# Eight-core conditional residual block: the depthwise convolution as products with diagonal matrices, silu as one function, the gate applied in channel order

## The chip, the cores and the metric

The kernel runs on all 8 cores of one Trainium2 chip. Each core has 16 of the 128 sequences and all the weights; the cores exchange nothing. The metric is device time in microseconds (us) of the slowest core. Engines: PE is TensorE (products; PEld its weight loads), DVE is VectorE, ACT is ScalarE, POOL is GpSimd, SP issues the DMAs. PE writes to eight PSUM banks, from which DVE and ACT read.

## What is computed

Two residual layers, here without the parts that play no role:

```python
# layer 0, x: (128, 64, 256), d_inner = 512, d_state = 16
xr, gate = split(x @ W_in.T, 2)
xr = xr + t_emb[:, None, :]
xc = silu(depthwise_conv(xr, W_conv, 4 taps, causal) + b_conv)
xn = layernorm(xc) * ln_g + ln_b
Bm, Cm, dt = split(xn @ W_xproj.T, 3)
Ad = 1 + tanh(dt @ W_dt.T + b_dt) * 0.01 * A        # A = -tanh(A_log)
Bd = Bm * minimum(norm(xn), 1)
h = clip(h * Ad + Bd * xn, -10, 10)                  # scan over 64 times
y = Cm . h + D * xn
x = x + y * silu(gate) @ W_out.T
# layer 1: modulated attention, 16 heads of 16 channels, styles from cond
x = x + attention(normalised(x * s1)) @ W_w.T + v @ W_u.T
```

## The kernel before

A core's 16 sequences are two halves of 8; each half has 4 tiles of 16 times, so that a tile `n` (0 to 7) is 128 tokens (16 times x 8 sequences). All layouts are 128 partitions by 512: channels on partitions in four blocks of 128 (channel order), or tokens on partitions (token order). Everything is fp32, except where bf16 is named.

A tile goes through these helpers. `project_in` (PE, L457, 8 products of 128x128) gives xr in channel order, `add_style` (DVE, L1084) adds the condition. The convolution: `take_tap` (ACT, L743) or `tap` (DVE, L1097 and L1100) multiply a shifted window by one tap's column, four instructions a tap; `add_taps` (L274) and `convolve` (L279) add the four, on POOL or DVE. `tanh` (ACT, L752) and `silu` (DVE, L1108) make xc = cv * (1 + tanh(cv/2)), twice silu. `transpose_xc` (PE, L465) turns it to token order, `stats_front` (DVE, L1114), `root_front` (POOL), `bias_front`, `normalise` (ACT, L759), `gain` and `shift` (L261, L268) give xn. The scan's inputs are made from xn in two ways. `first_part`, `first_rest`, `second_part` and `third_part` split it into three bf16 parts, which SP stores to DRAM (L375) and loads again in another order (L385). `project_bc` (L473), `take_bc`, `norm`, `scale_b`, `widen_bc`, `turn_bc` (PE, L481), `take_bc3`, `decay`, `decays`, `split_b`, `lay_b` (POOL, L965), `weights` (PE, L491) and `take_weights` (ACT, L813) make the small matrices.

`spread(n, i)` (PE, L504) writes the inputs of two steps of the scan to two of three PSUM banks `ps_u`; `scan(n, t)` (DVE, L1194, 128 of them) adds one and clips. PE may write a bank only when the scan three steps earlier is done. `read_out` (PE, L515) sums over the states into `ps_y`, `add_skip` (DVE, L1202) adds D * xn and gives `yd`. The gate: `project_gate` (PE, L524, 2 products with 512 columns, token order), `tanh_gate` (ACT, L820), `silu_gate` (DVE, L1208), `gate` (L307, POOL or DVE) gives `yg`, `transpose_yg` (PE, L532) and `take_ygT` (ACT, L826, with the factor 0.5) bring it to channel order, `project_out` (PE, L541) and `residual` (DVE, L1213) end the layer.

The second layer follows by tile (`style`, `transpose_xm`, `stats_style`, `transpose_z`, `project_qk` L567, `project_v` L577) and then by pair `i` (0 to 7) of sequences: `block_keys` (L326), `scores` (PE, L589), `subtract_max` (DVE, L1231 and L1235), `exp` (ACT, L862), `transpose_p` (L605), `block_values`, `transpose_v`, `weigh_v` (L615), `divide`, `transpose_o`, `project_wu` (L635), `demodulate_out` (L1254), `join`, `final`, `store_out`. Pairs 4 to 7 need all tiles up to 7.

`keep_busy(n, k)` (PE, L645) issues k bf16 products of 512 columns into `ps_y` whose result is never read; I call them fillers.

The order of the work on each engine is a list of calls written out in the code, one list per engine, and each engine runs its list in turn. Each helper waits on semaphores for what it reads. The table `BANKS` says which PSUM bank each product of each tile takes; `claim` makes PE wait until the last reader of that bank is done.

## Time and profile before

| | |
|---|---|
| median of 3 runs | 290.89 us (288.45 to 290.94) |
| profiled execution, its own time | 289.05 us |
| its span on the slowest core | 287.3 us |
| spans of the eight cores | 281.2 to 287.3 us |
| busy PE, DVE, POOL, ACT | 262.1, 225.7, 136.0, 132.7 us |
| first scan begins, last scan ends | 60.0 us, 229.4 us |

The span runs from the first to the last instruction of a core; the time of a run has some 1.75 us around it. PE's busy time is modelled at the ends of products, so that short waits can be hidden in it. A granted clock of 1.00 is 2.4 GHz, of 0.50 1.2 GHz.

### The profile page before, as it was taken

The numbers are of one execution on the slowest core, as the hardware profiler recorded it, in microseconds if no ns is written. First come the engines' busy times: TensorE is split into PE (matmuls) and PEld (weight loads), VectorE is DVE, ScalarE is ACT, GpSimd is POOL, SyncE is SP. The second block draws the span as 40 slices with busy tenths as digits, with TensorE's granted clock in tenths as the row PEclk, the third lists the DMA queues.
The fourth block names the chain that finished last, engine by engine and source line by source line (L and its number), as shares of the span: only waits on it lengthen the run. The fifth ranks groups of instructions, "written<-read, shape, count | busy, mean of one in ns | idle before, by whom it ended". The sixth has DMA issues, their size and how long they took to land.

```text
span 287.3 us, 6314 instructions; the slowest of 8 cores (281.2 to 287.3 us)
## 1 busy us (share of the span) xinstructions
PE 262.1 (91%) x2086; PEld 166.3 (58%) x2086; DVE 225.7 (79%) x417; ACT 132.7 (46%) x330; POOL 136.0 (47%) x179
## 2 busy tenths in 40 slices
PE   0859989999979989989889999999999999999993
PEld 0859785566324425425325556368578468987882
DVE  5473887879989988978898877988887877468753
ACT  0462998384864234815133232242134267446820
POOL 4023259967766457695363463553262501193021
PEclk9968979999999999999999999999999999999999
DMA  5886028621060171441341502510000000000011
GB/s 96 163 215 217 2 65 118 132 37 39 1 111 21 37 110 39 70 60 39 76 74 37 99 14 55 82 31 2 0 3 0 2 0 2 21 22 22 1 51 43
DMA packets 18576, 15.84 MB, mean 55 GB/s; under 512 B 5984, under 2 KB 17376, under 8 KB 18416
## 3 DMA queue, kind: packets, MB, share of 16 engines
q1 hardware_dynamic: 18544, 15.44, 26.9%
q8 instruction: 17, 0.28, 0.4%
q14 instruction: 15, 0.12, 0.2%
HBM read 11.24 MB, written 4.19 MB: 54 GB/s over the span
## 4 chain that ended last, share of the span: by engine, by line
PE 78%; ACT 5%; DVE 4%; DMA 4%; issue 4%; SPq 2%; POOL 1%; DVEq 0%; ACTq 0%; POOLq 0%
PE ps_y L645 13%; PE ps_y L515 11%; PE ps_u L504 7%; PE ps L524 5%; PE ps L567 5%; PE ps L457 4%; DMA x_all<-xT_dram 4%; PE ps L541 4%; PE ps L635 3%; DVE g L1194 2%; PE ps L615 2%; PE ps L577 2%; PE ps L473 2%; ACT taps L743 2%; PE ps L481 2%
## 5 line engine op out<-in xcount | busy, mean ns | idle before, releaser
L1194 DVE CUSTOM_DVE_ANT_0 g<-ps_u,g,hi 128x512 f32<-128x512 f32 x126 | 101.6, 807 | 15.1 <-PE ps_u L504 7.4
L645 PE MATMUL ps_y<-ident_bf 128*128 128x512 bf16 x214 | 52.5, 380 | 0.2 <-DVE yd L1202 0.2
L515 PE MATMUL ps_y<-g,cms 128*32 128x512 f32 x256 | 33.1, 603 | 0.3 <-DVE g L1194 0.3
L645 PEld LDWEIGHTS ps_y<-ident_bf 128*128 128x128 bf16 x214 | 19.6, 100 | 23.3 <-issue 4.4
L457 PE MATMUL ps<-x_all,WinT 128*128 128x128 f32 x128 | 21.7, 344 | 11.6 <-DMA WinT<-WinT_dram 8.3
L504 PE MATMUL ps_u<-xs,Wb 64*128 64x512 bf16 x128 | 27.4, 386 | 3.7 <-DVE g L1194 3.4
L743 ACT ACTIVATE taps<-xr,cols 128x128 f32<-128x128 f32 x80 | 25.0, 389 | 7.6 <-DVE xr L1084 6.9
L457 PEld LDWEIGHTS ps<-x_all,WinT 128*128 128x128 f32 x128 | 20.7, 256 | 12.1 <-issue 8.7
L274 POOL TENSOR_TENSOR cv<-cv,taps 128x512 f32<-128x512 f32 x8 | 10.7, 1338 | 27.2 <-DVE cv L1097 13.4
L504 PEld LDWEIGHTS ps_u<-xs,Wb 64*128 64x128 bf16 x128 | 6.8, 92 | 28.4 <-issue 20.2
L326 POOL TENSOR_TENSOR room<-qk_all,head_scale 128x512 f32<-128x512 f32 x16 | 16.6, 1057 | 13.4 <-PE ps L589 9.9
L524 PE MATMUL ps<-WinT,x_all 128*128 128x512 f32 x32 | 15.7, 612 | 0.0
L965 POOL TENSOR_TENSOR b_rows<-b_terms,cols 128x768 bf16<-128x768 bf16 x8 | 12.4, 1549 | 4.4 <-PE ps L491 4.1
L541 PE MATMUL ps<-ygT,WoutT 128*128 128x128 f32 x112 | 14.2, 280 | 0.3 <-ACT ygT L826 0.3
L541 PEld LDWEIGHTS ps<-ygT,WoutT 128*128 128x128 f32 x112 | 13.0, 191 | 2.1 <-issue 2.1
L935 POOL TENSOR_TENSOR rsC<-veC,half_pow 128x1 f32<-128x1 f32 x8 | 4.4, 548 | 20.7 <-DVE veC L1122 16.2
L813 ACT ACTIVATE Wb<-ps 128x512 bf16<-128x512 f32 x16 | 9.4, 595 | 10.3 <-PE ps L491 10.2
L567 PE MATMUL ps<-zT,L1T 128*128 128x128 f32 x112 | 14.1, 279 | 0.0
L567 PEld LDWEIGHTS ps<-zT,L1T 128*128 128x128 f32 x112 | 13.1, 192 | 1.1 <-issue 1.1
L343 POOL TENSOR_TENSOR room<-f,x_all 128x256 f32<-128x256 f32 x4 | 3.4, 851 | 21.7 <-DVE f L337 21.7
L862 ACT ACTIVATE room<-room 128x512 f32<-128x512 f32 x16 | 10.0, 630 | 6.5 <-DVE room L1235 6.2
L766 ACT ACTIVATE parts<-xn 128x512 bf16<-128x512 f32 x8 | 5.0, 624 | 14.6 <-POOL xn L268 10.1
(212 smaller groups left out, 534.7 us busy)
## 6 DMA issues: line engine op xcount, KB each, us to landing
xn_parts<-parts SPq DMA_DIRECT2D x24, 128.0 KB, 2.3
xs<-xn_parts SPq DMA_DIRECT2D x16, 192.0 KB
xs<-xn_parts SPq DMA_DIRECT2D x16, 128.0 KB
L1T<-L1T_dram SPq DMA_DIRECT2D x1, 1280.0 KB, 14.8
WinT<-WinT_dram SPq DMA_DIRECT2D x2, 512.0 KB, 11.0
xs<-xn_parts SPq DMA_DIRECT2D x16, 64.0 KB
out_dram<-room SPq DMA_DIRECT2D x8, 128.0 KB, 2.2
WoutT<-WoutT_dram SPq DMA_DIRECT2D x1, 512.0 KB, 15.0
```

The lines of the kernel that those rows point to most:

```text
L274: e.tensor_tensor(acc, acc, taps[:, 2 * h], ALU.add).then_inc(s[f"half{h}"], 1)
L326: ins = e.tensor_tensor(kbd[:, i % 2, :, c, :].rearrange("p h (b t) -> p h b t", b=2), k_all[:, c, 2 * i:2 * i + 2, :].unsqueeze(1).to_bro ...
L457: mm = pe.matmul(ps[:, m * P:(m + 1) * P], WinT[:, k, m * P:(m + 1) * P], x_of(n)[:, k, :], start=(k == 0), stop=(k == KC - 1))
L504: pe.matmul(ps_u[step % UB][:, :], Wb[chain_rows(j), n % 2, i, :], xs[chain_rows(j), n % 2, i, :], start=True, stop=True)\
L515: mm = pe.matmul(ps_y[32 * w:32 * w + 32, :], cms[:, n % 2, w, 32 * u:32 * u + 32], g[:, 4 * w + u, :], start=(u == 0), stop=(u == 3))
L524: mm = pe.matmul(ps[:, :], x_of(n)[:, k, :], WinT[:, k, DI:2 * DI], start=(k == 0), stop=(k == KC - 1))
L541: mm = pe.matmul(ps[:, c * P:(c + 1) * P], WoutT[:, m, c * P:(c + 1) * P], ygT[:, m * P:(m + 1) * P], start=(m == 0), stop=(m == MC - 1))
L567: mm = pe.matmul(ps[:, (w * KC + c) * P:(w * KC + c + 1) * P], L1T[:, w, k, c * P:(c + 1) * P], zT[:, k, :], start=(k == 0), stop=(k == KC ...
L645: pe.matmul(ps_y[:, :], ident_bf[:, :], ident_bf[:, :].unsqueeze(1).to_broadcast([P, 4, P]), start=True, stop=True)
L743: ins = act.activation(dst, xr[:, m, t0:t0 + T, :].rearrange("p t s -> p (t s)"), ACT.Identity, bias=col["conv_b"][:, m:m + 1] if k == 0 e ...
L965: pool.tensor_tensor(b_rows[:, :, 0:TERMS * SPC].rearrange("p q (e b) -> p q e b", b=SPC), b_terms[:, :, :].unsqueeze(3).to_broadcast([P, ...
L1194: dve._custom_dve(bass.dve_ops.TENSOR_ADD_SAT, out=g[:, t % RING, :], in0=ps_u[step % UB][:, :], in1=before, s0=hi[:, at], s1=lo[:, at]).t ...
```

## The change

- The convolution is done by PE. ACT makes 16 diagonal matrices `diag[m, k]` once (identity times the column of tap k in channel block m), and the new `convolve(n)` issues 16 products of 128x128 that sum the four taps in PSUM. Taps and their sums go from ACT, DVE and POOL.
- ACT's `silu(n)` reads that bank and applies Silu with the bias, four instructions of 128 columns; `tanh`, DVE's `silu` go. xc is now silu and not twice it, so the epsilon is 1e-5 for 4e-5.
- The gate: `project_gate` gives channel order, in 8 products of 128x128. ACT's `silu_gate` applies Silu. `transpose_y` turns `yd` before the gate, and DVE's `gate` multiplies the transposed bank by `sg` into `ygT`. `tanh_gate`, DVE's `silu_gate`, `yg` and `take_ygT` go.
- Fillers multiply zeros, and those of tile 0 wait for `zeros` alone; there are 93 and were 214. The three `ps_u` banks and bank 7 may hold other products ahead of the first scan.
- All five lists of calls and the bank table are written anew. The first scan now comes after three tiles' front part, before after four.
- `f2` lies on top of `f`; ACT and `room` hold a few small tensors in other places.

```diff
-        def add_taps(e, n, h):
...
-            e.tensor_tensor(acc, acc, taps[:, 2 * h], ALU.add).then_inc(s[f"half{h}"], 1)
-
-        def convolve(e, n):
...
-            e.tensor_tensor(cv[:, :, :], cv[:, :, :], taps[:, 1], ALU.add).then_inc(s["conv"], 1)
...
+            def claim_scan(step):
+
+                if step < UB:
+                    claim("scan", NG + step)
...
+            def convolve(n):
+
+                pe.wait_ge(s["dg"], MC)
+                pe.wait_ge(s["xr"], n + 1)
+                ps = claim("cv", n)
+                t0 = n % TPC * T
+                for m in range(MC):
+                    for k in range(TAPS):
+                        mm = pe.matmul(ps[:, m * P:(m + 1) * P], diag[:, m, k, :],
+                                       xr[:, m, t0 + k:t0 + k + T, :].rearrange("p t s -> p (t s)"), start=(k == 0),
+                                       stop=(k == TAPS - 1))
+                mm.then_inc(s["conv"], 1)
...
-                for k in range(KC):
-                    mm = pe.matmul(ps[:, :], x_of(n)[:, k, :], WinT[:, k, DI:2 * DI], start=(k == 0),
-                                   stop=(k == KC - 1))
+                for m in range(MC):
+                    for k in range(KC):
+                        mm = pe.matmul(ps[:, m * P:(m + 1) * P], WinT[:, k, DI + m * P:DI + (m + 1) * P], x_of(n)[:, k, :],
+                                       start=(k == 0), stop=(k == KC - 1))
...
-            def transpose_yg(n):
-                pe.wait_ge(s["yg"], n + 1)
-                ps = claim("ygT", n)
+            def transpose_y(n):
+                pe.wait_ge(s["yd"], n + 1)
+                ps = claim("ydT", n)
...
-                pe.wait_ge(s["w_const"], W_CONST)
+                else:
+                    pe.wait_ge(s["w_const"], 2)
+                some = zeros[:, :].bitcast(BF16)
                 for _ in range(products):
-                    pe.matmul(ps_y[:, :], ident_bf[:, :], ident_bf[:, :].unsqueeze(1).to_broadcast([P, 4, P]), start=True,
-                              stop=True)
+                    pe.matmul(ps_y[:, :], some[:, 0:P], some[:, DI:2 * DI], start=True, stop=True)
...
+            def diagonals(m):
+                act.wait_ge(s["ld_cols"], 16)
+                for k in range(TAPS):
+                    ins = act.activation(diag[:, m, k, :], ident, ACT.Copy, scale=conv_w[:, m, k:k + 1])
+                ins.then_inc(s["dg"], 1)
+
+            def silu(n):
+                act.wait_ge(s["conv"], n + 1)
...
                 for m in range(MC):
+                    ins = act.activation(xc[:, m, :], product("cv", n)[:, m * P:(m + 1) * P], ACT.Silu,
+                                         bias=col["conv_b"][:, m:m + 1])
+                ins.then_inc(s["xc"], 1)
...
+                act.activation(sg[:, n % 2], product("gate", n)[:, :], ACT.Silu).then_inc(s["sg"], 1)
...
+            def gate(n):
+                dve.wait_ge(s["ydT"], n + 1)
+                dve.wait_ge(s["sg"], n + 1)
+                if n > 0:
+                    dve.wait_ge(s["outp"], n)
+                dve.tensor_tensor(ygT[:, :], product("ydT", n)[:, :], sg[:, n % 2], ALU.mult).then_inc(s["ygT"], 1)
```

How PE's list changed stands best in three places. First its beginning. Before (L457 is `project_in`, L426 and L436 the folds, L465 `transpose_xc`, L473 `project_bc`, L446 `sum_squares`, L481 `turn_bc`):

```order
1 L457 MATMUL ps<-x_all,WinT 128x128 x16
2 L426 MATMUL ps<-room 128x16 x4
3 L457 MATMUL ps<-x_all,WinT 128x128 x16
4 L436 MATMUL ps<-WxT,room 128x48 x8
5 L465 MATMUL ps<-cols,xc 128x128 x4
6 L645 MATMUL ps_y<-ident_bf 128x512
7 L473 MATMUL ps<-gWxT,xc 128x48 x4
8 L645 MATMUL ps_y<-ident_bf 128x512 x19
9 L446 MATMUL ps<-sq_cond,room 128x16 x20
10 L465 MATMUL ps<-cols,xc 128x128 x4
```

The same place now (L644 fillers, L439 `project_in`, L451 `convolve`, L460 `transpose_xc`, L468 `project_bc`, L418 `fold_norm`, L408 `fold_dt`):

```order
1 L644 MATMUL ps_y<-zeros 128x512 x13
2 L439 MATMUL ps<-x_all,WinT 128x128 x16
3 L408 MATMUL ps<-room 128x16 x4
4 L644 MATMUL ps_y<-zeros 128x512 x3
5 L451 MATMUL ps<-xr,diag 128x128 x32
6 L460 MATMUL ps_u<-cols,xc 128x128 x4
7 L439 MATMUL ps_u<-x_all,WinT 128x128 x8
8 L468 MATMUL ps_u<-gWxT,xc 128x48 x4
9 L418 MATMUL ps<-WxT,room 128x48 x8
10 L451 MATMUL ps<-xr,diag 128x128 x16
```

Fillers stand in front, two `convolve` come between the first two `project_in` and the first transposes, and the second pair of `project_in` has moved back to one.

Second, PE from `spread(4,4)` on, before (L504 `spread`, L491 `weights`, L524 `project_gate`, L532 `transpose_yg`, L541 `project_out`, L515 `read_out`):

```order
123 L504 MATMUL ps_u<-xs,Wb 128x512 x2
124 L491 MATMUL ps<-ident_bf,b_rows 64x128 x8
125 L645 MATMUL ps_y<-ident_bf 128x512 x3
126 L524 MATMUL ps<-WinT,x_all 128x512 x2
127 L504 MATMUL ps_u<-xs,Wb 128x512 x2
128 L481 MATMUL ps<-cols,bc_wide 128x16 x3
129 L645 MATMUL ps_y<-ident_bf 128x512 x2
130 L504 MATMUL ps_u<-xs,Wb 128x512 x2
131 L532 MATMUL ps<-cols,yg 128x128 x4
132 L541 MATMUL ps<-ygT,WoutT 128x128 x8
133 L504 MATMUL ps_u<-xs,Wb 128x512 x2
```

And now (L500 `spread`, L521 `project_gate`, L476 `turn_bc`, L547 `transpose_xm`, L574 `project_v`, L511 `read_out`):

```order
131 L500 MATMUL ps_u<-xs,Wb 128x512 x2
132 L521 MATMUL ps<-x_all,WinT 128x128 x8
133 L500 MATMUL ps_u<-xs,Wb 128x512 x2
134 L476 MATMUL ps<-cols,bc_wide 128x16 x3
135 L547 MATMUL ps<-cols,xm 128x128 x2
136 L574 MATMUL ps<-zT,L1T 128x128 x4
137 L644 MATMUL ps_y<-zeros 128x512
138 L500 MATMUL ps_u<-xs,Wb 128x512 x2
139 L451 MATMUL ps<-xr,diag 128x128 x16
140 L500 MATMUL ps_u<-xs,Wb 128x512 x2
141 L511 MATMUL ps_y<-g,cms 32x512 x8
```

`convolve(7)` stands between the last two `spread` of the tile, as `convolve(3)` to `convolve(6)` do in the tiles before, and attention work of earlier tiles stands where fillers stood.

Third, PE after `project_qk(7)`, before (L567 it, L635 `project_wu`, L577 `project_v`, L605 `transpose_p`, L624 `transpose_o`, L589 `scores`, L597 `transpose_v`, L615 `weigh_v`):

```order
247 L567 MATMUL ps<-zT,L1T 128x128 x8
248 L635 MATMUL ps<-room,L1T 128x128 x4
249 L635 MATMUL ps<-v_all,L1T 128x128 x4
250 L577 MATMUL ps_u<-zT,L1T 128x128 x4
251 L605 MATMUL ps_y<-cols,room 128x128 x4
252 L624 MATMUL ps<-cols,room 128x128 x2
253 L589 MATMUL ps_u<-room,qk_all 64x256 x8
254 L597 MATMUL ps<-cols,v_all 128x128 x2
255 L615 MATMUL ps<-vbd,room 64x34 x16
```

And now (L564 `project_qk(7)`, L574 `project_v(7)`, L586 `scores`, L594 `transpose_v`, L602 `transpose_p`):

```order
252 L564 MATMUL ps<-zT,L1T 128x128 x8
253 L574 MATMUL ps_y<-zT,L1T 128x128 x4
254 L586 MATMUL ps<-room,qk_all 64x256 x8
255 L594 MATMUL ps<-cols,v_all 128x128 x2
256 L586 MATMUL ps<-room,qk_all 64x256 x2
257 L586 MATMUL ps_y<-room,qk_all 64x256 x2
258 L586 MATMUL ps<-room,qk_all 64x256 x2
259 L586 MATMUL ps_y<-room,qk_all 64x256 x2
```

The products of pairs 1 to 3 that followed `project_qk(7)` now stand ahead of it.

## Rows read from the trace of the kernel before

**Rows 1.** The page: busy us by engine; shares of the chain that ended last.
```profile
PE 262.1 (91%) x2086; PEld 166.3 (58%) x2086; DVE 225.7 (79%) x417; ACT 132.7 (46%) x330; POOL 136.0 (47%) x179
...
PE 78%; ACT 5%; DVE 4%; DMA 4%; issue 4%; SPq 2%; POOL 1%; DVEq 0%; ACTq 0%; POOLq 0%
```

**Rows 2.** Stretches: us; busy PE, PEld, DVE, ACT, POOL; granted clock; DMA share; GB/s.
```profile
0.00:60.00 60.00, 47.33 (x293) 37.08 (x294) 40.37 (x93) 34.80 (x86) 27.71 (x38) 0.91 0.58 125
60.00:229.40 169.40, 162.61 (x1141) 85.14 (x1140) 147.20 (x250) 68.16 (x177) 93.85 (x126) 1.00 0.24 43
229.40:287.30 57.90, 52.13 (x658) 44.05 (x654) 38.18 (x77) 29.71 (x69) 14.44 (x17) 0.99 0.07 20
```

**Rows 3.** Pieces of the chain: start us, us, what (two records per fp32 product).
```profile
51.13 5.39 PE ps_y L645 x25
...
111.97 1.98 PE ps L457 x16
...
122.41 1.91 PE ps L524 x4
...
157.26 1.79 PE ps L541 x16
```

**Rows 4.** Busy time in the second tile of scans.
```profile
81.40:103.20 21.80, 19.85 (x132) 7.92 (x124) 20.63 (x36) 8.22 (x22) 12.90 (x18) 1.00 0.31 56
```

**Rows 5.** Groups by line and shape: busy us, mean ns, idle before.
```profile
L743 ACT ACTIVATE taps<-xr,cols 128x128 f32<-128x128 f32 x80 | 25.0, 389 | 7.6 <-DVE xr L1084 6.9 <-POOL cv L274 0.7
...
L307 POOL TENSOR_TENSOR yg<-yd,sg 128x512 f32<-128x512 f32 x5 | 6.4, 1272 | 0.5 <-issue 0.5
...
L1108 DVE SCALAR_TENSOR_TENSOR xc<-th,cv 128x512 f32<-128x512 f32 x8 | 5.7, 712 | 0.0
...
L1208 DVE SCALAR_TENSOR_TENSOR sg<-thg,ps 128x512 f32<-128x512 f32 x8 | 5.4, 676 | 0.0
```

**Rows 6.** All engines at the start, in order of time.
```profile
5.30 0.48 DVE L1028 MEMSET zeros<- 128x512 f32 x1
...
8.33 6.22 PE L457 MATMUL ps<-x_all,WinT 128*128 128x128 f32 x32 [8.33 <-DMA WinT<-WinT_dram]
8.61 0.23 DVE L1035 CAST ident_bf<-cols 128x128 bf16<-128x128 f32 x1 [2.82 <-DMA cols<-cols_dram]
...
12.85 2.45 ACT L743 ACTIVATE taps<-xr,cols 128x128 f32<-128x128 f32 x8 [2.17 <-DVE xr L1084]
...
18.79 6.13 PE L457 MATMUL ps<-x_all,WinT 128*128 128x128 f32 x32 [3.25 <-DMA x_all<-xT_dram]
```

**Rows 7.** ACT in order of time at a table load.
```profile
40.50 1.28 ACT L732 ACT_TABLE_LOAD   x1
41.79 0.34 ACT L732 ACTIVATE dmr<-dm 128x160 f32<-128x160 f32 x1
```

**Rows 8.** All engines from the first `turn_bc` to the first scan.
```profile
41.66 2.31 SPq L385 DMA_DIRECT2D xs<-xn_parts  x6
...
42.94 0.81 PE L481 MATMUL ps<-cols,bc_wide 128*128 128x16 f32 x6 [1.10 <-ACT z L759]
...
51.27 1.49 POOL L965 TENSOR_TENSOR b_rows<-b_terms,cols 128x768 bf16<-128x768 bf16 x1
...
57.03 0.64 PE L491 MATMUL ps<-ident_bf,b_rows 128*64 128x128 bf16 x16
...
59.97 0.81 DVE L1194 CUSTOM_DVE_ANT_0 g<-ps_u,zeros,hi 128x512 f32<-128x512 f32 x1 [0.96 <-PE ps_u L504]
```

**Rows 9.** Pieces of the chain near the end.
```profile
249.07 1.79 PE ps L567 x16
...
282.78 0.70 DVE room L1254
```

**Rows 10.** Groups by line and shape in the attention.
```profile
L326 POOL TENSOR_TENSOR room<-qk_all,head_scale 128x512 f32<-128x512 f32 x16 | 16.6, 1057 | 13.4 <-PE ps L589 9.9 <-ACT qk_all L845 3.3
...
L1231 DVE TENSOR_REDUCE mx<-ps 128x8 f32<-128x512 f32 x10 | 6.8, 684 | 0.0
```

More of the change, by code:

```diff
@@ L132, in build @@
         xn = sb("xn", [P, DI])
[L133 removed]
+        diag = sb("diag", [P, MC, TAPS, P])
         ss = sb("ss", [P, 1])
@@ new lines, in _ @@
+            transpose_xc(0); project_in(2); project_bc(0); fold_norm(); convolve(2); project_bc(1)
+            transpose_xc(1); project_gate(0); turn_bc(0); project_bc(2); transpose_xc(2); sum_squares()
+            keep_busy(0, 2); weights(0, 0); weights(0, 1); keep_busy(0, 3); spread(0, 0); keep_busy(0, 7)
+            spread(0, 1); turn_bc(1); keep_busy(0, 4); spread(0, 2); keep_busy(0, 7); spread(0, 3)
+            project_in(3); spread(0, 4); keep_busy(0, 3); turn_bc(2); keep_busy(0, 1); spread(0, 5)
@@ new lines, in _ @@
+            read_out(1, 0); read_out(1, 1); weights(3, 0); spread(2, 0); transpose_xc(4); project_bc(4)
+            read_out(1, 2); spread(2, 1); read_out(1, 3); weights(3, 1); spread(2, 2); project_gate(2)
+            transpose_y(1); transpose_xm(0); spread(2, 3); project_in(5); keep_busy(2, 2); spread(2, 4)
+            keep_busy(2, 3); transpose_z(0); project_qk(0); spread(2, 5); turn_bc(4); project_v(0); spread(2, 6)
+            convolve(5); spread(2, 7); read_out(2, 0); read_out(2, 1); weights(4, 0); spread(3, 0)
@@ new lines, in _ @@
+            read_out(3, 3); weights(5, 1); spread(4, 2); project_out(2); transpose_y(3); transpose_z(1)
+            spread(4, 3); project_in(7); project_qk(1); spread(4, 4); project_gate(4); spread(4, 5); turn_bc(6)
+            transpose_xm(2); project_v(1); keep_busy(4, 1); spread(4, 6); convolve(7); spread(4, 7)
+            read_out(4, 0); read_out(4, 1); weights(6, 0); spread(5, 0); read_out(4, 2); read_out(4, 3)
+            transpose_xc(7); spread(5, 1); project_bc(7); project_out(3); spread(5, 2); transpose_y(4)
```

404 lines of the change are left out of this document (158 added, 246 removed), and 28 rows, old and new, of tables (BANKS, FREED).

## The prediction

> **What bounds the kernel now.** I read the busy shares and the chain of waits first [rows 1]: TensorE (PE) is busy 91% of the span and carries 78% of the chain that ended last, VectorE (DVE) 79% and 4%. Then the three stretches [rows 2]: up to the first scan (60.0 us; PE busy 47.3, DVE 40.4), the 128 scans (169.4 us; PE 162.6, DVE 147.2), and what follows the last scan (57.9 us; PE 52.1). So PE's queue sets the pace. But much of what it runs are fillers (L645), 214 products that nobody needs, about 0.22 us each (25 in 5.39) [rows 3]: 46 us. They stand where PE would have waited. The question is how much real work may take their place, and whether it costs more than they did. Tile by tile [rows 4] both engines can be nearly full: PE 19.9 and DVE 20.6 of 21.8 us in the second tile of scans.
>
> **PE's ledger.** I price PE's helpers by the pieces of the chain [rows 3]: eight fp32 products of 128x128 take 1.79 to 1.98 us (`project_in`, `project_out`), so about 0.24 each; the old gate, two products of 512 columns, 1.91. The smaller helpers are priced in the same way from such pieces.
> - `convolve`, 16 products for each of 8 tiles. The trace of before has no product with a diagonal matrix; the shape is that of `project_in`, so 2 x 1.95 = 3.9 us (3.6 to 4.0), 31.2 in all.
> - The gate as 8 products of 128 columns: 1.95 for 1.9, 0.4 in all.
> - Fillers: 93 for 214, so -121 x 0.217 = -26.3.
> Sum +5.4 us. Counting the calls in the two written orders, by stretch: up to the first `spread` PE's list goes from 41.6 to 36.9 us (three `convolve` in, 52 fillers, two `project_in`, one `turn_bc` and one `transpose_xc` out); between the first and the last `spread` from 158.5 to 180.3 (five `convolve` +19.5, two `project_in` +3.9, two pairs of sequences of the attention brought forward and small pieces +13.4, 69 fillers -15.0); after the last `spread` from 55.2 to 43.5.
>
> **DVE, ScalarE (ACT), GpSimd (POOL).** DVE loses 8 `silu` at 0.71 us, 8 `silu_gate` at 0.68 [rows 5], and up to the first scan its taps and sums; the gate becomes 8 x about 0.69 out of PSUM (bounded by the 0.68 of `silu_gate`, which read PSUM too, and the 1.27 us that POOL's gate took). Its list before the first scan falls by some 19 us; between first and last scan it grows by about 9 of 157 by my prices, because attention work comes forward (four more `subtract_max`). ACT loses its 104 taps, of which 80 took 25.0 us, and gets 16 diagonals and 32 silus of 128 columns, at the taps' 0.31 (eight in 2.45, [rows 6]) to 0.39 each some 16 us. None of this is on the path after the start, as ACT is busy only 68 of 169 us in the scans [rows 2]; it is worth nothing there. POOL loses its sums and gates (0 for the same reason).
> The silu function brings table loads: 8 in the changed order against 3. A load took 1.28 us and the next function began right behind it, at 41.79 after 40.50 [rows 7]: five more are 6.4 us of ACT; none stands ahead of a late wait except the one between silu and exp near the end, covered by scans. (The Trainium skill, "ScalarE: Activation LUTs", section "What ACT_TABLE_LOAD costs", adds a drain to each load and comes to about 2.66 us a switch; five would be 13.3 us. The rows here show no drain, and ACT has the room either way.)
>
> **Up to the first scan: 60 becomes 48.** Now PE waits for W_in until 8.33 and for x from about 15.5 to 18.79; the second wait left the clock at 1.2 GHz, and 16 products took 6.13 us instead of 3.9 [rows 6]. The changed PE starts fillers when `zeros` is written, at 5.8. Thirteen take 2.8 us at 2.4 GHz, twice that at 1.2; I take 4.5, so 10.3. Then in turn: `project_in` 0 and 1 (3.9), `fold_dt` and 3 fillers (1.7), `convolve` 0 and 1 (7.8) at 23.7; the diagonals need 16 x 0.31 = 5 us of ACT behind the columns (8.6, [rows 6]) and are there at 14 to 15. Transposes, `project_in(2)`, `project_bc`, `fold_norm` (5.1), `convolve(2)` (3.9), `project_bc`, transposes, gate and `turn_bc(0)` (4.1): 36.8, against 43.7 before [rows 8]. From there before needed 9.0 us to the end of `lay_b(0)` (52.76), one table load among them that isn't there now: 44.5, plus one `root_front` (0.55) in front on POOL. From there weights, their eviction and `spread` took 2.9 us (57.03 to 59.97) [rows 8]. So 48. The second path, the parts of xn out and back in, is as near: its loads were issued from 41.66 [rows 8]; here xn(0) and its third part come some 3 us earlier by the same steps. When they landed isn't shown, except that it was before the first `spread`. For both paths I allow 46 to 51.
>
> **The scans: 169.4 becomes 188.** PE's list held 158.5 and the stretch took 10.9 more. With the same excess the changed list takes 191.2; with none but the few us that the prices miss (the trace's 162.6 busy against 158.5), 184. In before DVE had more to do than PE in the second tile (20.6 against 19.9 busy, [rows 4]), which is where PE waits; now PE's list is the longer in seven of eight tiles, so I take a third of the excess off: 188.
>
> **After the last scan: 57.9 becomes 51.** The list shrinks by 11.7. But before, pair 3's products and `project_wu` filled PE between `project_qk(7)` (249.07, [rows 9]) and the fourth pair's `weigh_v`; now only `project_v(7)` is left there, and `block_keys(4)` and `(5)` stand on DVE ahead of the `subtract_max`. The path there is the eviction of q and k (0.6), the keys (1.5; POOL took 2 x 1.06), `scores` (1.0), the maximum and its subtraction (2 x 0.69) and the exponential (0.6) [rows 10]: 5.1 us, in which PE has little but `project_v(7)` and the next `scores`. I take 5 us of idle time with what DVE has queued ahead. The end behind the last product (4.5 us, 282.8 to 287.3, [rows 9]) stays.
>
> **Sum:** 48 + 188 + 51 = 287 us of span, and the 1.75 us around it (289.05 against 287.3): **289**. That is the profiled execution's own time again; the median of the three runs is 290.89. About 1% is what a measurement of this kernel can tell from no change, so 288.0 to 293.8 counts as the same.
>
> **Rivals.** *Faster, 278.* The fillers in the scans only lay in time that DVE set, so what replaces them is free up to DVE's pace. Then the stretch is real PE work, 164.6 (180.3 less 72 fillers), plus the old excess 10.9: 175.5, and the total 48 + 175.5 + 51 + 1.75 = 276, with a bit of loss 278. For it: DVE's 147.2 busy becomes only some 156. Against it: the fillers are real instructions in a queue in order and still 72 there; PE was idle just 6.8 us in the scans.
> *Slower, 299.* `convolve(n)` is 3.9 us in one piece between `spread(n',6)` and `spread(n',7)`. Three PSUM banks of scan input hold at most three scans, 2.4 us, so DVE stands still for 1.5 to 2 us, five times. That costs only when DVE is late afterwards and PE must wait for it: from the point at which DVE with what is set between its scans needs as long as PE's list of that tile (22 to 24 us; my prices give DVE 16 to 23.6). Then 5 x 2 us, 198 in place of 188, and 299. Against it: DVE has 2 us or more to spare in most tiles.
> A smaller one belongs to the last: with fewer fillers PE may fall to 1.2 GHz again after a wait. In the trace 3.3 us of idle time came before such a stretch, and the 16 products in it lost 2.2 us [rows 6]. (The Trainium skill, "TensorE: Matmul & The Clock Gate", section "The HAM clock gate", also says that an idle engine falls to half rate; the trace agrees.) Two such stretches are 4 us, and would lift the forecast to 293.
>
> **How the numbers follow.** The ledger case, 284 to 294.5: 0.48. Faster rival, 274 to 284: 0.28. Slower rival, up to 304: 0.24. The range 279 to 299 leaves out the faster half of one and the slower half of the other, and takes in the bounds of the first scan (46 to 51), the scans (184 to 192) and the tail (48 to 54). Of the ledger case a third lies below 288.0, nearly all of the rest within 1%, so faster 0.16 + 0.28 = 0.44, same 0.28 + 0.02 = 0.30, slower 0.26.
>
> **What would show it.** The profile of the changed kernel should have: the first scan at 46 to 51 us; 16 products of `convolve` in 3.6 to 4.0 us; PE over 95% busy between first and last scan, over 184 to 192 us, with DVE idle in front of scans for `ps_u` some 25 us in all, most of it behind `convolve`; table loads of 1.28 us that nobody waits for; PE idle about 5 us behind `project_qk(7)`. If PE's idle time in the scans grows and the stretch is over 193, the slower rival holds; if the stretch is under 180, the pieces cost PE less than I priced them. A tenth more or less on each product of `convolve` moves the result by 3 us.

## The result: 310.1 us, slower, with most cores at a lower TensorE clock

The changed kernel took 310.1 us (308.44 to 310.44, 4 runs), the kernel before 290.91 us beside it (288.45 to 292.43): ratio 1.067, 95% interval 1.055 to 1.080. The forecast was 289, range 279 to 299, so it was wrong on sign and size.

The cores of the profiled execution, each with its span and its mean granted clock:

```profile
core 0: 306.6 us, clock 0.878
core 1: 305.8 us, clock 0.879
core 2: 306.2 us, clock 0.879
core 3: 306.1 us, clock 0.879
core 4: 280.8 us, clock 0.972
core 5: 281.3 us, clock 0.972
core 6: 304.1 us, clock 0.881
core 7: 306.1 us, clock 0.876
```

There are two kinds of cores here, and nothing between them: 281 us and 304 to 307 us. All eight run the same program on inputs of one size. In the kernel before, the eight cores lay between 281.2 and 287.3 us, at 0.976 to 0.985. In each of the six recorded executions of the changed kernel, four or six cores were of the long kind, always in pairs (0 and 1, 2 and 3, and so on), and which pairs changed from execution to execution. Long cores with a mean clock under 0.9 also appear now and then in the kernel before (3 of its 40 executions beside the experiments below, at 304.5 to 314.7 us), and those are left out of its times; in the changed kernel they are in every execution, so they are part of that kernel's time.

The page of the slowest core: busy time, and PE's granted clock in 40 slices of 7.7 us. The first line answers to the first of [rows 1].

```profile
PE 288.8 (94%) x2317; PEld 209.5 (68%) x2317; DVE 206.1 (67%) x378; ACT 112.2 (37%) x263; POOL 101.8 (33%) x154
...
PEclk9988675888888888888888899999999999996998
```

The row of 8s is the finding: the clock isn't at one of its two levels (0.5 is 1.2 GHz, 1.0 is 2.4 GHz) but at a third value, from the third slice to the twenty-third. Finer stretches of core 0 (us; busy PE, PEld, DVE, ACT, POOL; granted clock; DMA share; GB/s) give its value and its two ends:

```profile
12.00:15.00 3.00, 3.00 (x29) 2.98 (x27) 0.69 (x1) 0.00 (x0) 0.00 (x0) 1.00 0.76 214
...
16.00:20.00 4.00, 4.00 (x29) 3.62 (x29) 0.42 (x2) 1.74 (x4) 0.00 (x0) 0.81 0.89 279
170.00:175.00 5.00, 5.00 (x35) 3.92 (x34) 4.17 (x10) 1.68 (x6) 0.80 (x4) 0.81 0.20 52
...
176.00:180.00 4.00, 4.00 (x38) 2.49 (x36) 3.17 (x7) 1.50 (x5) 1.73 (x3) 1.00 0.10 19
```

It is full from 12 to 15 us and 0.81 from 16 us, and again 0.81 up to 175 us and full from 176 us, with PE 100% busy on both sides of both. In between it is 0.81, except where PE falls to 0.50 for a while (a mean of 0.66 from 32.0 to 52.5 us). On the six long cores it begins between 15.0 and 15.5 us and ends between 174.1 and 175.3 us, and from its begin to its end it is 158.9 to 160.1 us on each, the same on both cores of a pair.

What that costs is seen by the three stretches (up to the first scan, the scans, the rest), as in [rows 2], first of core 4, which kept its clock, then of core 0, which didn't:

```profile
0.00:47.20 47.20, 40.42 (x307) 34.27 (x310) 22.13 (x49) 23.80 (x57) 14.76 (x28) 0.92 0.59 136
47.20:228.20 181.00, 177.81 (x1501) 121.75 (x1510) 152.03 (x271) 66.68 (x155) 79.19 (x118) 0.99 0.26 47
228.20:280.80 52.60, 42.90 (x501) 34.13 (x499) 32.26 (x61) 21.61 (x51) 7.78 (x10) 0.95 0.06 19
```

```profile
0.00:55.60 55.60, 49.00 (x311) 41.93 (x312) 21.56 (x49) 23.80 (x57) 14.95 (x28) 0.81 0.49 116
55.60:252.90 197.30, 195.75 (x1509) 132.48 (x1507) 152.31 (x271) 66.72 (x155) 79.13 (x118) 0.89 0.24 43
252.90:306.60 53.70, 44.05 (x501) 35.13 (x499) 32.25 (x61) 21.70 (x51) 7.76 (x10) 0.92 0.06 18
```

DVE, ACT and POOL do the same work in the same busy time on both cores; only PE's column differs. Core 0 loses 8.4 us up to the first scan, 16.3 in the scans, 1.1 behind them: 25.8 us. Core 4 is where the forecast's own terms can be read: 47.2, 181.0 and 52.6 us, against the 48, 188 and 51 forecast.

The start of PE, core 4 and then core 0, in order of time (start, us, what; two records per fp32 product). They answer to the PE lines of [rows 6]. The last line of core 0 ends at the edge of the stretch asked for, inside its two `convolve`.

```profile
5.84 4.64 PE L644 MATMUL ps_y<-zeros 128*128 128x512 bf16 x13 [5.84 <-DVE zeros L1008]
10.31 3.73 PE L439 MATMUL ps<-x_all,WinT 128*128 128x128 f32 x32
13.98 1.06 PE L408 MATMUL ps<-room 16*128 16x16 f32 x8
15.19 0.59 PE L644 MATMUL ps_y<-zeros 128*128 128x512 bf16 x2 [0.16 <-issue]
15.63 7.31 PE L451 MATMUL ps<-xr,diag 128*128 128x128 f32 x64
```

```profile
5.84 5.73 PE L644 MATMUL ps_y<-zeros 128*128 128x512 bf16 x13 [5.84 <-DVE zeros L1008]
11.36 3.81 PE L439 MATMUL ps<-x_all,WinT 128*128 128x128 f32 x32
15.11 1.17 PE L408 MATMUL ps<-room 16*128 16x16 f32 x8
16.21 0.96 PE L644 MATMUL ps_y<-zeros 128*128 128x512 bf16 x3
17.00 3.24 PE L451 MATMUL ps<-xr,diag 128*128 128x128 f32 x23
```

Now the fillers (L644) start at 5.84 us and run until the clock is up or nearly so, and `project_in(0)` and `(1)` (L439) follow at the full clock. (The granted clock prints 1.00 in these first microseconds on every core, the lower level too, so the level is read here from the lengths of the records: the 13 fillers of core 0 start 0.43 us apart, those of [rows 3] 0.22.) In the kernel before, the first product waited for W_in and ran at the lower level from the start: 6.22 us for the same 32 records [rows 6], 3.73 here. On core 0 the 0.81 begins while `fold_dt` (L408) or the fillers behind it run, ahead of `convolve(0)` (L451). So the convolution on the diagonals hadn't yet run when the clock fell.

### The profile page after: what moved, and what is told of

It reads as the page before. It is cut to its first block and busy times, and to the rows that moved or that the text cites. A ratio compares the mean times of both kernels' runs of the same rounds, so it can differ in the third digit from the quotient of the medians.

```text
span 306.6 us, 6549 instructions; the slowest of 8 cores (280.8 to 306.6 us)
## 1 busy us (share of the span) xinstructions
PE 288.8 (94%) x2317; PEld 209.5 (68%) x2317; DVE 206.1 (67%) x378; ACT 112.2 (37%) x263; POOL 101.8 (33%) x154
## 5 line engine op out<-in xcount | busy, mean ns | idle before, releaser
L451 PE MATMUL ps<-xr,diag 128*128 128x128 f32 x256 | 36.7, 314 | 0.0
L451 PEld LDWEIGHTS ps<-xr,diag 128*128 128x128 f32 x256 | 35.5, 227 | 1.6 <-issue 1.5
L644 PE MATMUL ps_y<-zeros 128*128 128x512 bf16 x93 | 30.5, 459 | 6.3 <-DVE zeros L1008 5.8
L511 PE MATMUL ps_y<-g,cms 128*32 128x512 f32 x256 | 34.9, 652 | 0.0
L500 PE MATMUL ps_u<-xs,Wb 64*128 64x512 bf16 x128 | 27.5, 415 | 0.8 <-ACT Wb L805 0.8
L644 PEld LDWEIGHTS ps_y<-zeros 128*128 128x128 bf16 x93 | 9.4, 115 | 18.2 <-issue 10.6
L914 POOL TENSOR_TENSOR rsA<-veA,half_pow 128x1 f32<-128x1 f32 x8 | 4.4, 548 | 48.5 <-DVE veA L1078 48.5
L741 ACT ACTIVATE xc<-ps,cols 128x128 f32<-128x128 f32 x32 | 9.1, 369 | 24.9 <-PE ps L451 21.0
L564 PE MATMUL ps<-zT,L1T 128*128 128x128 f32 x128 | 16.9, 288 | 0.5 <-issue 0.5
L500 PEld LDWEIGHTS ps_u<-xs,Wb 64*128 64x128 bf16 x128 | 6.3, 92 | 15.8 <-issue 8.2
L564 PEld LDWEIGHTS ps<-zT,L1T 128*128 128x128 f32 x128 | 15.6, 199 | 1.9 <-issue 1.8
L439 PEld LDWEIGHTS ps<-x_all,WinT 128*128 128x128 f32 x112 | 15.0, 215 | 1.7 <-issue 1.6
L439 PE MATMUL ps<-x_all,WinT 128*128 128x128 f32 x112 | 15.9, 304 | 0.0
L521 PE MATMUL ps<-x_all,WinT 128*128 128x128 f32 x112 | 15.5, 297 | 0.0
L305 POOL TENSOR_TENSOR room<-qk_all,head_scale 128x512 f32<-128x512 f32 x12 | 12.4, 1058 | 8.7 <-DVE room L305 3.9
L521 PEld LDWEIGHTS ps<-x_all,WinT 128*128 128x128 f32 x112 | 14.4, 209 | 1.0 <-issue 1.0
L511 PEld LDWEIGHTS ps_y<-g,cms 128*32 128x32 f32 x256 | 6.4, 112 | 11.9 <-issue 11.5
## 6 DMA issues: line engine op xcount, KB each, us to landing
L1T<-L1T_dram SPq DMA_DIRECT2D x1, 1280.0 KB, 11.9
```

The lines of the kernel that those rows point to most:

```text
L305: ins = e.tensor_tensor(kbd[:, i % 2, :, c, :].rearrange("p h (b t) -> p h b t", b=2), k_all[:, c, 2 * i:2 * i + 2, :].unsqueeze(1).to_bro ...
L439: mm = pe.matmul(ps[:, m * P:(m + 1) * P], WinT[:, k, m * P:(m + 1) * P], x_of(n)[:, k, :], start=(k == 0), stop=(k == KC - 1))
L451: mm = pe.matmul(ps[:, m * P:(m + 1) * P], diag[:, m, k, :], xr[:, m, t0 + k:t0 + k + T, :].rearrange("p t s -> p (t s)"), start=(k == 0), ...
L500: pe.matmul(ps_u[step % UB][:, :], Wb[chain_rows(j), n % 2, i, :], xs[chain_rows(j), n % 2, i, :], start=True, stop=True)\
L511: mm = pe.matmul(ps_y[32 * w:32 * w + 32, :], cms[:, n % 2, w, 32 * u:32 * u + 32], g[:, 4 * w + u, :], start=(u == 0), stop=(u == 3))
L521: mm = pe.matmul(ps[:, m * P:(m + 1) * P], WinT[:, k, DI + m * P:DI + (m + 1) * P], x_of(n)[:, k, :], start=(k == 0), stop=(k == KC - 1))
```

## Experiments

Fourteen kernels ran, each beside the kernel before, on four chips: e1 to e4 on one, e5 to e8 on a second, e9 to e11 on a third, e12 to e14 on a fourth. Which chip the six executions of the changed kernel ran on isn't on record. So runs of one group differ by their edit alone, and across groups the chip is a second difference. Where no trace was kept of an execution, a core at 0.81 is told by its mean clock (0.87 to 0.89) and its span (over 301 us). All times of a trace count from the core's own first instruction; how far apart the cores start isn't shown. Names used in the expectations: START, what the changed start does to the clock; CONVOLVE, the products with diagonals do it; DENSITY, the fuller PE queue as a whole does it.

### No fillers at the start (e1)

```diff
-            keep_busy(0, 13); project_in(0); project_in(1); fold_dt(); keep_busy(0, 3); convolve(0); convolve(1)
+            project_in(0); project_in(1); fold_dt(); convolve(0); convolve(1)
```

> The changed kernel without its 16 fillers ahead of convolve(0), so that TensorE starts when W_in lands, on each core at another time (6.5 to 9.3 us), and at the low clock. Theory START (the granted clock of 0.81 comes from all cores running dense products at full clock together right after the start): no core shows 0.81, spans of 281 to 285 us, time 283 to 287. Theory CONVOLVE (the new products of 128x128 with the diagonals bring it): most cores show 0.81 soon after convolve(0), from some 18 us on, and the time stays at 305 to 312. Theory DENSITY (the fuller TensorE queue as a whole brings it): 0.81 too, but it may begin later, in the scans, 300 to 312.

Measured: 284.51 us (283.61 to 286.09), ratio to before 0.989 (0.982 to 0.996). No core of any execution fell to 0.81. Sixteen products of zeros, gone, took 26 us off. Its core 4 in the first two stretches:

```profile
0.00:47.40 47.40, 37.31 (x292) 34.00 (x294) 22.26 (x49) 23.67 (x57) 14.77 (x28) 0.92 0.63 136
47.40:228.20 180.80, 177.62 (x1501) 121.56 (x1510) 152.07 (x271) 66.61 (x155) 79.12 (x118) 0.99 0.26 47
```

They are core 4's with the fillers to 0.2 us, so the start fillers gave nothing to this core, though it kept its clock and though W_in landed on it last of all eight in e1 (9.30 us). On core 5, where W_in was there at 6.56 us, the first scan came at 44.6 us without them and at 47.9 with them. The eight cores' first scans came at 44.3 to 49.8 us.

### Diagonals of zeros (e2)

```diff
-                    ins = act.activation(diag[:, m, k, :], ident, ACT.Copy, scale=conv_w[:, m, k:k + 1])
+                    ins = act.activation(diag[:, m, k, :], ident, ACT.Copy, scale=0.0)
```

> The changed kernel with diagonals of zeros: the convolution is left out of the result (xc is silu of the bias alone), every instruction stays. START: the clock of 0.81 begins at 15 us as in the changed kernel, since nothing ahead of convolve(0) is changed; 305 to 312 us. CONVOLVE: zeros take no current, so no 0.81, spans of 281, time 283. DENSITY: between them, as downstream data is poorer too.

Measured: 308.5 us; two to six cores at the low clock in three of four executions, none in the fourth (285.3 us). What the diagonals hold isn't needed for it. The trace kept is that of the fourth, so when it began in the others isn't seen.

### The kernel before, with the start fillers (e3)

```diff
+            def warm_up(products):
+                pe.wait_ge(s["w_const"], 2)
+                some = zeros[:, :].bitcast(BF16)
+                for _ in range(products):
+                    pe.matmul(ps_y[:, :], some[:, 0:P], some[:, DI:2 * DI], start=True, stop=True)
-            project_in(0); project_in(1); fold_dt(); project_in(2); project_in(3); fold_norm(); transpose_xc(0)
+            warm_up(13); project_in(0); project_in(1); fold_dt(); project_in(2); project_in(3); fold_norm(); transpose_xc(0)
```

> The kernel before with 13 fillers of zeros put ahead of project_in(0), as the changed kernel has them, and nothing else. START: the clock of 0.81 appears from about 15 us on and the time goes from 290 to some 305. CONVOLVE and DENSITY: no 0.81; 288 to 292 us, as the first products run at full clock but start 2 us later.

Measured: 308.68 us (306.49 to 310.35, six executions, every one with two to six cores at the low clock), where the kernel before ran in 287.88. This kernel has no diagonal product at all. Cores 0 and 4 of the profiled execution, then two stretches of core 0:

```profile
core 0: 304.0 us, clock 0.891
...
core 4: 282.9 us, clock 0.987
```

```profile
16.00:17.00 1.00, 1.00 (x10) 1.00 (x9) 1.00 (x2) 0.35 (x3) 1.00 (x1) 0.81 1.16 326
170.00:175.00 5.00, 5.00 (x29) 3.15 (x28) 3.53 (x9) 1.68 (x6) 0.68 (x3) 0.81 0.04 12
```

The same value and the same beginning as in the changed kernel; the end comes by 176 us again (1.00 from 176 to 180). It costs 21.1 us a core. The start fillers alone make it, in either kernel. CONVOLVE and DENSITY fall with this run and the first, which ran on one chip.

### A wait ahead of the first convolution (e4)

```diff
-            ... fold_dt(); keep_busy(0, 3); convolve(0); convolve(1)
+            ... fold_dt(); pe.wait_ge(s["ld_l1"], 16); convolve(0); convolve(1)
```

> The changed kernel with an idle stretch of TensorE put between fold_dt and convolve(0), by a wait for the weights of the attention (landed at 22 to 25 us), in place of 3 fillers. START: the clock of 0.81 still begins at 15 us, as all that comes before is unchanged; 308 to 318 us. CONVOLVE: 0.81 begins only behind 25 us, or not at all if the run-up matters; then 288 to 292 us. DENSITY: 0.81 begins behind 25 us, 310 or more.

Measured: 312.59 us (311.5 to 314.17), low clock in every execution. On core 0 PE stood idle for 4.49 us before `convolve(0)` started at 20.32, and the value was there in the gap already:

```profile
16.00:17.00 1.00, 0.00 (x0) 0.00 (x0) 0.42 (x2) 0.98 (x4) 0.00 (x0) 0.81 0.94 317
170.00:175.00 5.00, 5.00 (x38) 4.58 (x36) 2.69 (x6) 1.11 (x2) 1.39 (x2) 0.81 0.11 28
```

So what decides lies ahead of 15 us, and an idle PE does not take it back: after a stretch at 0.50 (18 to 24 us) the clock is at 0.81 again and holds to 175 us.

### No fillers anywhere, in both kernels (e5, e8)

The changed kernel without its 93 fillers, and the kernel before without its 214; each call of `keep_busy` is deleted.

> The changed kernel without any of its 93 fillers. LEDGER (fillers are real time in TensorE's queue): the 72 between the first and last scan fall away with 0.22 us each, so about 12 to 15 us less than the kernel without start fillers, some 270 us. RIVAL COVER (they lie in time that others set): no gain, 283 to 285. RIVAL CLOCK (waits now let the clock fall to 1.2 GHz): more stretches at 0.50 in the scans and 285 to 300.

> The kernel before without any of its 214 fillers. LEDGER: 141 fillers in its scans are 30 us; TensorE was idle 7 us of 169 there, VectorE 22, so at most about 20 us come off: 265 to 280. RIVAL COVER: nothing, 287 to 291. RIVAL CLOCK: waits let the clock fall to 1.2 GHz and real products take up to 1.6 times as long: 295 to 320.

Measured: the changed kernel took 285.61 us (284.17 to 286.25), ratio 0.988 (0.982 to 0.994); the kernel before took 305.03 us (302.93 to 318.22, the longest with cores at the low clock), ratio 1.053 (1.044 to 1.063). First the changed kernel, two stretches around the first scan, then the kernel before, the first two tiles of scans; the granted clock is the third number from the right:

```profile
36.00:60.00 24.00, 18.68 (x107) 15.51 (x106) 16.46 (x36) 11.03 (x26) 12.97 (x24) 0.57 0.47 91
60.00:230.00 170.00, 163.13 (x1382) 115.29 (x1380) 140.53 (x251) 62.55 (x145) 72.09 (x106) 0.97 0.24 43
```

```profile
60.00:81.00 21.00, 15.66 (x84) 10.86 (x83) 17.49 (x32) 13.19 (x45) 14.12 (x22) 0.83 0.08 19
81.00:103.00 22.00, 15.64 (x83) 6.45 (x82) 18.85 (x32) 10.59 (x28) 11.89 (x14) 0.66 0.31 55
```

The kernel before needs its fillers: without them PE waits, falls to 0.50 for stretches of the scans (0.50 from 92 to 105 us), and 46 us of products that nobody needs are worth 16 us (305.0 against 288.7). The changed kernel has real work in these places (PE 163 of 170 us busy without a single filler), its clock in the scans stays at 0.97, and only the stretch around the first scan falls (0.57). There CLOCK has something; in the scans it has next to nothing. The time lies just above COVER's 283 to 285 us. LEDGER (77 fillers outside the start at 0.217 us, 17 us to gain) fails: against the 284.51 of the first run nothing was gained.

### What in the start: common start, number of fillers (e6, e7)

In e6 no filler runs; PE waits for a memset of DVE that ends at 11.2 us on every core, so that all eight begin their products at one time after their own start, at the lower level. In e7 there are 5 start fillers for 13 and none behind `fold_dt`.

```diff
+                dve.memset(g[:, 0:10, :], 0.0).then_inc(s["w_xs"], 1)
-            keep_busy(0, 13); project_in(0); project_in(1); fold_dt(); keep_busy(0, 3); convolve(0); convolve(1)
+            pe.wait_ge(s["w_xs"], 2); project_in(0); project_in(1); fold_dt(); convolve(0); convolve(1)
```

> No start fillers; TensorE waits for one more VectorE memset, which ends at about 10.1 us on every core, so that all cores start project_in(0) at the same moment, but at the low clock. ALIGNED (it is the common start that brings the clock of 0.81): 0.81 appears on some cores by about 20 us, 305 to 312 us. WARM (it takes real products at full clock from their first one on): no 0.81, about 2 to 3 us more than without start fillers, 285 to 289.

> Five start fillers for 13, and none behind fold_dt: all cores begin at 5.8 us, the fillers end at about 8.0 and the real products begin when W_in lands. ALIGNED: if the common start of fillers of zeros is enough, 0.81 and 305 to 312 us. WARM or common start of the real products: no 0.81 or only in some executions, 281 to 284 us otherwise.

Measured: e6 287.23 us (286.97 to 288.39, ten executions), ratio 0.995 (0.993 to 0.998); e7 285.41 us (284.3 to 286.19), ratio 0.987 (0.982 to 0.993). No core at 0.81 in either, so WARM holds in e6, and e7 came out 1.4 us above the 281 to 284 expected. Beginning at one time isn't enough, and five fillers aren't either. (On this chip no kernel with 13 start fillers ran; two of the 13 executions of the kernel before had long cores there.) In e6, on core 0, the 32 records took 6.59 us from 11.18 on, at the lower level up to 17.0 us.

### When the first products come (e9, e10, e11, e12)

In e9 PE waits for a late weight transfer between the 13 fillers and `project_in(0)`; e11, e12 and e10 have 9, 18 and 26 start fillers.

```diff
-            keep_busy(0, 13); project_in(0); ...
+            keep_busy(0, 13); pe.wait_ge(s["ld_l1"], 16); project_in(0); ...   (e9)
+            keep_busy(0, 9); project_in(0); ...                                (e11; 18: e12; 26: e10)
```

> The changed kernel with its 13 start fillers, after which TensorE waits for a weight transfer that lands late (that of the attention's projections) before project_in(0), so that between about 11 us and about 20 us it runs nothing. Two readings of what makes some cores fall to a granted clock of 0.81 near 15 us. FILLERS: what they ran up to 11 us is enough, so 0.81 begins at 15 to 16 us in some pairs of cores although TensorE stands idle then, and the time is 312 to 320 us. PRODUCTS: it takes the real products in all eight cores at the full clock from about 10 to 15 us, so no core shows 0.81 at 15 us, and the time is the 284.5 us of the run without start fillers plus the later start of the products (6 to 10 us), 290 to 295 us.

> The changed kernel with 26 start fillers in place of 13, so that the first real product comes some 3 us later (about 12 to 13 us in place of 9 to 10). FILLERS: 0.81 begins at the same 15 to 16 us in some pairs of cores. PRODUCTS: it begins some 3 us later, at 18 to 19 us. In both the time is 310 to 315 us, unless the lower clock doesn't come at all (then 286 to 289 us).

> The changed kernel with 9 start fillers in place of 13 (5, in an earlier run that also had none behind fold_dt, gave 285.4 us and no 0.81; 13 gave 310 us in every execution). If the lower clock comes by chance beyond a point, some executions show 0.81 in some pairs of cores (305 to 310 us) and others don't (284 to 287 us). If the fillers' own number doesn't matter but that TensorE never stands idle up to the first products does (fillers end before W_in lands with 9), none shows it: 284 to 287 us.

> The changed kernel with 18 start fillers, between the 13 that brought the granted clock of 0.81 in every execution (310 us) and the 26 that never did in ten (289.2 us). The first products then come at about 11 to 12 us. STEP: 0.81 is set off by the change from zero fillers to real products falling together with the rise of the clock, which came between 8.5 and 11.9 us in the cores seen so far; with 18 some cores' products come behind it, so a mixed result: some executions at 305 to 310 us, others at 286 to 288 us. NUMBER: if the fillers' number matters in another way, 18 is like 13: all at 308 to 311 us.

Measured. "First product" and "clock up" are the earliest and latest of the eight cores in the one profiled execution, "clock up" by the lengths of the records. For e11 and e12 that execution was one without 0.81, so the two columns don't show how the others of these kernels began:

| start fillers | first product, us | clock up, us | executions with 0.81 | time, us |
|---|---|---|---|---|
| 0 (e1) | 6.3 to 9.3 | 9.6 to 13.6 | 0 of 4 | 284.5 |
| 5 (e7) | 8.0 to 9.6 | 8.8 to 14.1 | 0 of 4 | 285.4 |
| 9 (e11) | 9.3 to 10.0 | 8.9 to 11.4 | 4 of 6 | 306.5 (285.3 to 309.2) |
| 13 (changed kernel) | 10.2 to 11.4 | 9.0 to 11.5 | 6 of 6 | 310.1 |
| 18 (e12) | 11.1 to 12.5 | 8.7 to 11.4 | 1 of 5 | 286.3 (284.8 to 309.8) |
| 26 (e10) | 12.8 to 14.4 | 8.5 to 11.9 | 0 of 10 | 289.2 |
| 13, then a wait (e9) | 20.2 to 24.3 | 9.7 to 11.7 | 0 of 4 | 298.5 |

FILLERS (that the fillers alone suffice) falls with e9: the same 13, and 0.81 never came; its time was over the 290 to 295 us that PRODUCTS gave. PRODUCTS asked for 0.81 to move with the products in e10, to 18 or 19 us; it didn't move, it was gone, in ten executions. So neither reading put on record held for both. What is left is a matter of when, and it is argued and not shown: 0.81 comes where the first real products begin about when the clock rises, near 10 to 11 us, and fades on both sides (9 and 18 fillers). On one chip, 9 start fillers brought it in four of six executions, and 26, or a wait behind 13, in none of fourteen; the other rows are from other chips. Inside one execution the times don't sort the cores: in the changed kernel's profile core 6 had its first product first (10.18 us) and fell, core 4 (10.31 us) kept its clock. NUMBER (18 like 13) fell too; STEP said mixed, and it was, though only one execution in five. e11 was mixed too, as its first reading said.

### Zeros in the first products (e13)

```diff
-  mm = pe.matmul(ps[:, m * P:(m + 1) * P], WinT[:, k, m * P:(m + 1) * P], x_of(n)[:, k, :],
+  mm = pe.matmul(ps[:, m * P:(m + 1) * P], WinT[:, k, m * P:(m + 1) * P], zeros[:, 0:P] if n < 2 else x_of(n)[:, k, :],
```

> The changed kernel, all fillers in place, but the first two tiles' input projections multiply W_in by zeros in place of x (so the first two tiles' contribution of x is left out, and the output isn't the reference's); same instructions, same times. DATA: the real numbers in these 32 products near 10 to 15 us set off the granted clock of 0.81; without them it doesn't come, and the time is that of the cores without it, 283 to 286 us. RATE: the rate of matrix work alone sets it off, whatever the numbers; 0.81 comes from 15 to 16 us in some pairs of cores in nearly every execution, 308 to 311 us.

Measured: 285.5 us (285.45 to 285.53, four executions), ratio 0.988 (0.981 to 0.995), and 0.81 in none. PE's start on core 0, then two stretches of it:

```profile
5.84 5.00 PE L644 MATMUL ps_y<-zeros 128*128 128x512 bf16 x13 [5.84 <-DVE zeros L1008]
10.68 3.73 PE L439 MATMUL ps<-zeros,WinT 128*128 128x128 f32 x32
```

```profile
16.00:20.00 4.00, 4.00 (x37) 4.00 (x36) 0.20 (x2) 1.52 (x2) 0.00 (x0) 1.00 0.93 315
60.00:175.00 115.00, 113.03 (x946) 80.62 (x951) 96.73 (x178) 39.46 (x97) 53.42 (x84) 1.00 0.31 54
```

All 13 fillers, the same instructions at the same times (first product at 10.0 to 11.4 us, clock up at 8.6 to 11.9), the same 98% busy PE afterwards: the x in the first two tiles' 16 products (32 records) is zero, and the clock stays. What follows from these two tiles has other numbers too, its first two `convolve` among them, but every later tile's own x is real. DATA holds as far as this goes, RATE falls: the same rate of work, and no 0.81. It changes numbers and no time. What it lacks is the changed kernel itself on the same chip; there 18 start fillers had brought 0.81 in one execution of five, and on the first chip 13 had brought it in 13 of 14.

### The changed kernel without the start fillers and without those behind the first tile (e14)

Besides the edit of e1, every `keep_busy(n, ...)` with n of 1 or more is deleted (45 products); 32 stay.

> The changed kernel without the 16 start fillers, as in an earlier run (284.5 us, ratio 0.989 to the kernel before), and also without the 40 or so fillers behind the first tile of scans, while those up to the end of the first tile stay. LEDGER: each filler is 0.217 us in TensorE's queue, the stretch gets shorter by up to 8 us: 276 to 280 us. COVER: they lie in time in which TensorE would wait for VectorE anyway: 283 to 286 us. CLOCK: without them waits let the granted clock fall to 0.50 in the scans, which costs 2 us or more: 286 to 290 us.

Measured: 283.45 us (282.48 to 283.6), ratio 0.980 (0.974 to 0.986), the best of all here. Its core 4:

```profile
0.00:46.20 46.20, 37.51 (x293) 33.97 (x294) 22.10 (x49) 23.89 (x57) 14.74 (x28) 0.92 0.61 139
46.20:226.10 179.90, 173.79 (x1471) 119.74 (x1473) 151.65 (x271) 66.81 (x156) 79.09 (x118) 0.98 0.26 47
226.10:277.00 50.90, 40.93 (x498) 32.99 (x490) 32.30 (x61) 21.47 (x51) 7.80 (x10) 1.00 0.07 20
```

In the scans 3.8 us of PE's busy time went (177.62 to 173.79) and 0.9 us of the stretch (180.8 to 179.9). COVER holds: most of these fillers lay in time in which PE would have waited. The larger part of what this core gained on e1's lies elsewhere: 1.2 us ahead of the first scan, where W_in came earlier (8.13 us for 9.30), and 1.7 us behind the last, where the clock stayed at 1.00 and had a mean of 0.95 in e1. LEDGER would have had 276 to 280 us. Against e1 the ratios' intervals just overlap (0.974 to 0.986, 0.982 to 0.996), so that these fillers can go is shown, that they cost something is likely only.

## Why the prediction was wrong, step by step

**The failed step** is in "Up to the first scan": "The changed PE starts fillers when `zeros` is written, at 5.8. Thirteen take 2.8 us at 2.4 GHz, twice that at 1.2; I take 4.5". I priced the fillers by their time in PE's queue alone. Their time was right (4.64 us on core 4), and they were worth nothing: 0.2 us between e1 and the changed kernel on that core. What they did was to let the first products of the eight cores begin at 10.2 to 11.4 us, about when the clock rose, and with them four or six cores ran at 0.81 from 15 to 175 us, in every execution. That is 25.8 us on a core, and all of the difference between 310.1 and the 284.5 of e1. That the fillers bring it is shown (e1 and e3, on one chip); by what step they do is not. No case of the forecast had a clock between the two levels; my only clock rival went the wrong way round, with *fewer* fillers costing 4 us.

The rows of before couldn't show the trigger: its own profiled execution had no 0.81. But the Trainium skill, "TensorE: Matmul & The Clock Gate", Part 1, under "Seeing it yourself", warns of a peak-current limiter that takes a die to 13/16 of the clock when three of its cores run dense matmuls, that it holds while the load lasts, and that zeroed inputs don't meet it. The value agrees (0.8125 rounds to the 0.81 of the rows), and e13 goes the same way, where with zeros in the first products it didn't come. That it is current that sets it off no run here shows. By that rule the changed kernel, with PE busier in all eight cores, was the one at risk, and I should have given it a rival: 0.81 over the 188 us of scans that I held to be bound by PE is 188/0.81 less 188, some 44 us, and 333 in all. The rest of the rule differs here, and the measurements decide: it came to pairs of cores and not to a die (cores 4 and 5 kept their clock while 6 and 7 lost it); it ended at 174 to 176 us although PE was then as busy as ahead of it; and e1 and e14 run eight dense cores for 280 us without meeting it.

The other steps, read on core 4:

- **`convolve` 3.9 us each (3.6 to 4.0).** Two in 7.31 us, the third in 3.80, one in the scans in 3.84. Right. A product with a diagonal costs what any other of its shape does: 277 ns a record on core 4, and 280 for `project_in`'s.

```profile
L451 PE MATMUL ps<-xr,diag 128*128 128x128 f32 x256 | 30.3, 277 | 0.0
...
L439 PE MATMUL ps<-x_all,WinT 128*128 128x128 f32 x112 | 14.0, 280 | 0.0
```

- **First scan at 48.** 47.2 us; on the cores at 0.81 it came at 52.7 to 55.6. Right for a core that keeps its clock.
- **Scans 188 us (184 to 192).** 181.0 us: 7 too much. PE's busy time was 177.8, where my list was 180.3 with my prices and some 184 with what they missed before. Five `convolve` account for less than 1 us of it (3.77 us from the start of one, at 104.83, to the next instruction, at 108.60, for 3.9); which of the other pieces was priced too high I haven't taken apart. The other part is the excess: PE was idle 3.2 us, against 6.8 before.
- **Ledger or cover.** The fillers were neither full price (e14: 45 fewer gave 0.9 us, not 9.8) nor was the stretch near the faster rival's 175.5. The stretch without any filler behind the first tile is still 179.9, and the kernel without any at all gained nothing on e1 (e5), so the -26.3 us for 121 fewer fillers was the wrong account: fillers are priced by what waits behind them, and here little did.
- **The slower rival's mechanism** was there, as priced (1.5 to 2 us), and cost nothing that shows. Core 4, around a `convolve`:

```profile
104.83 3.84 PE L451 MATMUL ps<-xr,diag 128*128 128x128 f32 x32
...
108.60 0.39 PE L500 MATMUL ps_u<-xs,Wb 64*128 64x512 bf16 x2
...
109.22 0.81 DVE L1150 CUSTOM_DVE_ANT_0 g<-ps_u,g,hi 128x512 f32<-128x512 f32 x1 [1.84 <-PE ps_u L500]
```

DVE stands still for 1.84 us behind the convolution, and has room for it: its waits for `ps_u` are 15.6 us of the stretch (25 forecast). The time came out on that rival's side for another reason.

- **Table loads.** Eight of 1.28 us against three, and as in [rows 7] the next function began at once. ACT at 41.84 and 43.13 us, core 4:

```profile
41.84 1.28 ACT L726 ACT_TABLE_LOAD   x1
43.13 0.34 ACT L726 ACTIVATE dmr<-dm 128x160 f32<-128x160 f32 x1
```

The 2.66 us a switch that the Trainium skill gives ("ScalarE: Activation LUTs", "What ACT_TABLE_LOAD costs") isn't seen here; by either figure nothing waited for it.
- **The gate on DVE** 0.69 us each. 4.8 us for 7 in the scans, 0.68. Right.
- **After the last scan 51, PE idle 5 us behind `project_qk(7)`.** 52.6 us. Idle time there on core 4 is 1.12, 0.16, 0.33, 1.16 and 0.73 us, 3.5 in all; then the clock was at the lower level for a while, and 16 records of `scores` took 1.99 us where they had taken 1.09. Together the size forecast.

```profile
247.67 1.09 PE L586 MATMUL ps<-room,qk_all 64*64 64x256 f32 x16 [1.12 <-DVE room L305]
...
255.80 1.99 PE L586 MATMUL ps<-room,qk_all 64*64 64x256 f32 x16
```

- **1.2 GHz with fewer fillers (4 us, 293).** It fell there too, but around the first scan, where the seven fillers at 45.83 took 3.17 us; the first scan was on time all the same.

The sum for a core that keeps its clock was 287 us of span and came out at 280.8; the edit itself, without its start fillers, is 1.1% faster than before (e1; interval 0.4 to 1.8%), and 2.0% (1.4 to 2.6%) with the fillers of the later tiles gone as well (e14).

## What to carry to other kernels

Look at the span and the granted clock of every core before anything else: two kinds of cores with one program are a clock, not a schedule, and no queue of the slowest core explains them. A filler isn't free because it stands in a wait: 13 of them at the start cost 21 to 26 us in two kernels here, so time a kernel with and without the start fillers, over several executions, before pricing anything behind them. And price a filler by what waits behind it (take a group out and see), since fillers in front of a queue that would wait anyway cost nothing, and give nothing back when they go, unless the clock falls (the kernel before: 16 us).
